# Own step lists for the first five and the last iterations of a software-pipelined gated block

### What does this kernel compute?

```python
x = x + tanh(g_xattn) * xattn(layernorm(x), ctx)
    # q = x@Wq+bq, k = y@Wk+bk, v = y@Wv+bv; 16 heads of 8; softmax; relu(out@W1+b1)@W2+b2
x = x + tanh(g_ffn) * ffn(layernorm(x))
    # h = rms(x)*n1; q,k = rms per head; causal softmax attention; @wo; first 32 channels of it zeroed
    # xf = rms(x)*n2; gate -> softmax -> top 2, renormalised
    # o0 = gelu(xf@e0_up)@e0_down          o1 = silu(xf@e1_w1)*(xf@e1_w2)@e1_down
    # o2 = gelu(gelu(gelu(xf@l1)@l2)@l3)@l4   o3 = gelu(gelu(xf@down)@up)@out
    # x + sum_e w_e * o_e, first 32 channels of the sum zeroed
```

### What does the change do?

Iterations 5 to 15 keep the table as it is. Iterations 0 to 4 (OPENING) and 16 to 20 (CLOSING) are replaced by a written list per engine, a step with its group behind the colon. Which steps come before and after the steady part does not change, only their order. The count of a PSUM bank's uses follows the new order, and a step that has to wait for several others waits in the order of their uses. The core of the diff:

```diff
+FILLING = 5
+OPENING = {
+    "PE": """
+        X.xv:0 X.xk:0 X.xnT:0 X.xq:0 X.s1.0.0:0 X.s1.0.1:0 X.s1.1.0:0 X.s1.1.1:0 X.s1.2.0:0 X.s1.2.1:0 X.s1.3.0:0
+        X.s1.3.1:0 X.nmT:0 X.xk:1 X.s2.0.0:0 X.s2.0.1:0 X.s2.1.0:0 X.xnT:1 X.s2.1.1:0 X.pv.0:0 X.s2.2.0:0 X.s2.2.1:0
+        X.pv.1:0 X.s2.3.0:0 X.pv.2:0 X.s2.3.1:0 X.xq:1 X.pv.3:0 X.xv:1 X.w1.0:0 X.w1.1:0 X.w2:0 X.s1.0.0:1 X.s1.0.1:1
+        X.s1.1.0:1 X.s1.1.1:1 S.hT:0 X.s1.2.0:1 X.s1.2.1:1 S.qk.0:0 S.qk.1:0 X.s1.3.0:1 X.s1.3.1:1 X.xk:2 X.nmT:1
...
+    "POOL": """
+        X.xb:0 X.xn:0 X.lo.k:0 X.lo.q:0 X.lo.k:1 X.xn:1 X.lo.q:1 S.hn:0 X.xb:1 S.xl:0 X.xn:2 S.lo.k:0 S.lo.q:0
+        X.lo.k:2 X.lo.q:2 X.xb:2 S.hn:1 X.xn:3 S.lo.k:1 S.lo.q:1 X.lo.k:3 X.lo.q:3 S.xf:0 S.xl:1 X.xb:3 S.hn:2 X.xn:4""",
+    "SP": """
+        X.load:0 X.load:1 X.puth.k:0 X.puth.q:0 X.putm.k:0 X.putm.q:0 X.nmD:0 X.puth.q:1 X.puth.k:1 X.putm.k:1
+        X.putm.q:1 X.load:2 X.nmD:1 S.puth.k:0 S.puth.q:0 S.putm.k:0 S.putm.q:0 X.puth.k:2 X.puth.q:2 X.putm.k:2
...
+CLOSING = {
...
+        S.s2.1.1:15 S.pv.0:15 S.s2.2.0:15 S.s2.2.1:15 S.pv.1:15 S.s2.3.0:15 S.s2.3.1:15 S.pv.2:15 S.pv.3:15 M.e0.up:14
+        M.e3.out:14 S.wo:15 M.e2.l3:14 M.e0.out:14 M.e2.out:14 S.xfT:15 M.e1.out:14 S.gate:15 M.e3.down:15 M.e2.l1:15
+        M.e1.w1:15 M.e3.up:15 M.e2.l2:15 M.e3.out:15 M.e0.up:15 M.e2.l3:15 M.e1.w2:15 M.e0.out:15 M.e2.out:15
+        M.e1.out:15""",
...
+def sequence(engine):
+
+    for word in OPENING[engine].split():
+        word, _, g = word.partition(":")
+        yield key_of(word), int(g)
+    for t in range(FILLING, GROUPS):
+        for key in ORDER[engine]:
+            yield key, t - LATE_BY[engine, key]
+    for word in CLOSING[engine].split():
+        word, _, g = word.partition(":")
+        yield key_of(word), int(g)
...
         def run(eng, name, emit):
-            for t in range(LAST + 1):
-                for key in ORDER[name]:
-                    if active(name, key, t):
-                        emit(Now(t, name, key), *key)
+            for key, g in sequence(name):
+                emit(Now(key, g), *key)
```

More of the change, by code:

```diff
@@ L97 @@
 }
+FILLING = 5
[5 more added lines that the diff above has]
+        X.s1.1.0:1 X.s1.1.1:1 S.hT:0 X.s1.2.0:1 X.s1.2.1:1 S.qk.0:0 S.qk.1:0 X.s1.3.0:1 X.s1.3.1:1 X.xk:2 X.nmT:1
+        X.s2.0.0:1 S.tk:0 S.tq:0 X.s2.0.1:1 X.s2.1.0:1 X.s2.1.1:1 X.pv.0:1 X.s2.2.0:1 X.xnT:2 X.s2.2.1:1 X.s2.3.0:1
+        X.pv.1:1 X.pv.2:1 X.s2.3.1:1 X.xq:2 X.pv.3:1 S.v:0 S.s1.0.0:0 S.s1.0.1:0 X.xv:2 X.w1.0:1 S.s1.1.0:0 X.w1.1:1
+        S.s1.1.1:0 S.s1.2.0:0 X.w2:1 X.s1.0.0:2 X.s1.0.1:2 S.s1.2.1:0 S.s1.3.0:0 S.s1.3.1:0 X.s1.1.0:2 X.s1.1.1:2
+        S.nmT:0 S.hT:1 X.s1.2.0:2 X.s1.2.1:2 S.qk.0:1 S.qk.1:1 X.s1.3.0:2 X.s1.3.1:2 S.s2.0.0:0 S.s2.0.1:0 S.s2.1.0:0
+        X.nmT:2 S.s2.1.1:0 S.pv.0:0 S.s2.2.0:0 S.s2.2.1:0 S.pv.1:0 X.xk:3 S.s2.3.0:0 S.pv.2:0 S.s2.3.1:0 S.tk:1 S.tq:1
+        X.s2.0.0:2 S.pv.3:0 X.s2.0.1:2 X.s2.1.0:2 X.xnT:3 X.s2.1.1:2 X.pv.0:2 X.s2.2.0:2 X.s2.2.1:2 X.s2.3.0:2
+        X.pv.1:2 X.xq:3 X.pv.2:2 X.s2.3.1:2 S.wo:0 X.pv.3:2 S.v:1 S.s1.0.0:1 S.s1.0.1:1 X.xv:3 X.w1.0:2 S.s1.1.0:1
+        S.xfT:0 S.s1.1.1:1 X.w1.1:2 M.e2.l1:0 S.s1.2.0:1 X.w2:2 S.s1.2.1:1 X.s1.0.0:3 M.e3.down:0 X.s1.0.1:3 M.e2.l2:0
+        M.e3.up:0 S.gate:0 M.e1.w1:0 S.s1.3.0:1 S.hT:2 S.s1.3.1:1 X.s1.1.0:3 M.e1.w2:0 S.nmT:1 X.s1.1.1:3 S.qk.0:2
+        X.s1.2.0:3 X.s1.2.1:3 X.s1.3.0:3 S.qk.1:2 X.s1.3.1:3 S.s2.0.0:1 S.s2.0.1:1 X.nmT:3 S.s2.1.0:1 S.s2.1.1:1
+        X.xk:4 S.s2.2.0:1 S.pv.0:1 S.s2.2.1:1 S.pv.1:1 S.s2.3.0:1 X.s2.0.0:3 S.tq:2 S.tk:2 X.s2.0.1:3 S.s2.3.1:1""",
+    "ACT": """
+        X.hi.k:0 X.xnT:0 X.hi.q:0 X.xv:0 X.nmT:0 X.hi.k:1 X.s2.0.0:0 X.s2.0.1:0 X.s2.1.0:0 X.xnT:1 X.s2.1.1:0
+        X.s2.2.0:0 X.s2.2.1:0 X.s2.3.0:0 X.s2.3.1:0 X.hi.q:1 X.w1.0:0 X.w1.1:0 X.xv:1 S.hT:0 S.qk.0:0 S.qk.1:0 S.sq:0
+        X.hi.k:2 X.nmT:1 X.s2.0.0:1 S.hi.k:0 S.hi.q:0 X.s2.0.1:1 X.s2.1.0:1 X.s2.1.1:1 X.s2.2.0:1 X.xnT:2 X.s2.2.1:1
+        X.s2.3.0:1 X.s2.3.1:1 X.hi.q:2 S.v:0 X.w1.0:1 X.xv:2 X.w1.1:1 S.nmT:0 S.hT:1 S.qk.0:1 S.qk.1:1 S.sq:1
+        S.s2.0.0:0 S.s2.0.1:0 X.nmT:2 S.s2.1.0:0 S.s2.1.1:0 S.s2.2.0:0 S.s2.2.1:0 X.hi.k:3 S.s2.3.0:0 S.s2.3.1:0
+        S.hi.k:1 S.hi.q:1 X.s2.0.0:2 X.s2.0.1:2 X.xnT:3 X.s2.1.0:2 X.s2.1.1:2 X.s2.2.0:2 X.s2.2.1:2 X.s2.3.0:2
+        X.hi.q:3 X.s2.3.1:2 S.ss:0 S.v:1 X.w1.0:2 X.xv:3 S.xfT:0 X.w1.1:2 M.e2.l1:0 M.e3.down:0 M.e2.l2:0 M.e3.up:0
+        M.e1.w1:0 S.hT:2 S.nmT:1 S.ge:0 S.qk.0:2 S.qk.1:2 S.sq:2 S.s2.0.0:1 X.nmT:3 S.s2.0.1:1 S.s2.1.0:1 X.hi.k:4
+        S.s2.1.1:1 S.s2.2.0:1 S.s2.2.1:1 S.s2.3.0:1 X.s2.0.0:3 X.s2.0.1:3 S.hi.k:2 S.s2.3.1:1 S.hi.q:2 X.s2.1.0:3
+        X.s2.1.1:3 X.s2.2.0:3 X.s2.2.1:3 X.s2.3.0:3 X.s2.3.1:3 X.xnT:4 X.hi.q:4 M.e0.up:0 S.ss:1 M.e2.l3:0 X.w1.0:3
+        X.w1.1:3 S.xfT:1 M.e2.l1:1 X.xv:4 M.e1.w1:1 M.e3.down:1 S.v:2 S.hT:3 S.nmT:2 S.qk.0:3""",
+    "DVE": """
+        X.ln:0 X.r.q:0 X.r.k:0 X.s1.0.0:0 X.s1.0.1:0 X.s1.1.0:0 X.s1.1.1:0 X.s1.2.0:0 X.s1.2.1:0 X.s1.3.0:0 X.s1.3.1:0
+        X.nm:0 X.r.k:1 X.ln:1 X.pv.0:0 X.pv.1:0 X.pv.2:0 X.pv.3:0 X.at:0 X.r.q:1 X.w2:0 S.ln:0 X.s1.0.0:1 X.s1.0.1:1
+        X.s1.1.0:1 X.s1.1.1:1 X.s1.2.0:1 X.s1.2.1:1 X.s1.3.0:1 X.s1.3.1:1 X.nm:1 S.qkn:0 X.ln:2 S.r.k:0 X.r.k:2
+        S.r.q:0 X.pv.0:1 X.pv.1:1 X.pv.2:1 X.r.q:2 X.pv.3:1 X.at:1 S.s1.0.0:0 S.s1.0.1:0 S.s1.1.0:0 S.s1.1.1:0
+        S.s1.2.0:0 X.w2:1 S.ln:1 X.s1.0.0:2 S.s1.2.1:0 S.s1.3.0:0 S.s1.3.1:0 S.nm:0 X.s1.0.1:2 X.s1.1.0:2 X.ln:3
+        X.s1.1.1:2 X.s1.2.0:2 X.s1.2.1:2 X.s1.3.0:2 X.s1.3.1:2 X.nm:2 S.qkn:1 S.pv.0:0 S.pv.1:0 X.r.k:3 S.pv.2:0
+        S.r.k:1 S.pv.3:0 S.r.q:1 S.at:0 X.pv.0:2 X.pv.1:2 X.pv.2:2 X.r.q:3 S.wo:0 S.fin:0 X.pv.3:2 X.at:2 S.s1.0.0:1
+        S.s1.0.1:1 S.s1.1.0:1 S.s1.1.1:1 S.s1.2.0:1 X.w2:2 X.s1.0.0:3 S.ln:2 S.s1.2.1:1 X.s1.0.1:3 X.ln:4 S.gate:0
+        S.g1:0 S.s1.3.0:1 S.s1.3.1:1 S.nm:1 X.s1.1.0:3 M.e1.w2:0 X.s1.1.1:3 X.s1.2.0:3 X.s1.2.1:3 X.s1.3.0:3
+        X.s1.3.1:3 X.nm:3 S.qkn:2 X.r.k:4 S.pv.0:1 S.pv.1:1 S.g2:0 S.r.k:2 S.pv.2:1 S.r.q:2 X.pv.0:3 S.pv.3:1 S.at:1
+        X.pv.1:3 X.pv.2:3 M.e3.out:0 X.pv.3:3 S.wo:1 X.r.q:4 X.at:3 S.s1.0.0:2 S.s1.0.1:2 M.e0.out:0 M.e2.out:0
+        M.e1.out:0 S.s1.1.0:2 S.s1.1.1:2 S.s1.2.0:2 S.fin:1""",
+    "POOL": """
[4 more added lines that the diff above has]
+        X.putm.q:1 X.load:2 X.nmD:1 S.puth.k:0 S.puth.q:0 S.putm.k:0 S.putm.q:0 X.puth.k:2 X.puth.q:2 X.putm.k:2
+        X.putm.q:2 X.load:3 S.nmD:0 X.nmD:2 S.puth.k:1 S.puth.q:1 S.putm.k:1 S.putm.q:1 X.puth.q:3 X.puth.k:3
+        X.putm.q:3 X.putm.k:3 X.load:4 S.nmD:1 X.nmD:3 S.puth.k:2 S.puth.q:2 S.putm.k:2 S.putm.q:2 X.puth.k:4
+        X.putm.k:4 X.puth.q:4""",
+}
@@ new lines @@
+CLOSING = {
+    "PE": """
+        S.pv.2:12 M.e3.out:11 X.s2.1.0:14 X.s2.1.1:14 S.pv.3:12 X.pv.0:14 X.s2.2.0:14 X.pv.1:14 X.s2.2.1:14
+        X.s2.3.0:14 M.e0.up:11 X.xnT:15 X.s2.3.1:14 X.pv.2:14 S.wo:12 X.pv.3:14 X.xq:15 M.e2.l3:11 S.s1.0.0:13
+        S.s1.0.1:13 M.e0.out:11 M.e2.out:11 M.e1.out:11 S.s1.1.0:13 X.w1.0:14 S.s1.1.1:13 X.w1.1:14 S.s1.2.0:13
+        S.xfT:12 X.s1.0.0:15 X.w2:14 X.xv:15 S.s1.2.1:13 M.e2.l1:12 M.e1.w1:12 S.s1.3.0:13 S.s1.3.1:13 M.e3.down:12
+        S.gate:12 X.s1.0.1:15 S.v:13 X.s1.1.0:15 S.hT:14 S.nmT:13 X.s1.1.1:15 X.s1.2.0:15 X.s1.2.1:15 S.qk.0:14
+        S.qk.1:14 X.s1.3.0:15 X.s1.3.1:15 M.e2.l2:12 X.nmT:15 M.e3.up:12 S.s2.0.0:13 M.e1.w2:12 S.s2.0.1:13
+        S.s2.1.0:13 S.s2.1.1:13 S.s2.2.0:13 X.s2.0.0:15 S.pv.0:13 S.pv.1:13 S.s2.2.1:13 S.tq:14 X.s2.0.1:15 S.tk:14
+        S.pv.2:13 S.s2.3.0:13 S.s2.3.1:13 M.e3.out:12 X.s2.1.0:15 S.pv.3:13 X.pv.0:15 X.s2.1.1:15 X.s2.2.0:15
+        M.e1.out:12 X.s2.2.1:15 X.s2.3.0:15 X.pv.1:15 M.e0.up:12 X.s2.3.1:15 X.pv.2:15 S.wo:13 X.pv.3:15 M.e2.l3:12
+        S.s1.0.0:14 S.s1.0.1:14 M.e0.out:12 M.e2.out:12 S.v:14 X.w1.0:15 S.s1.1.0:14 X.w1.1:15 S.s1.1.1:14 S.s1.2.0:14
+        S.xfT:13 X.w2:15 M.e2.l1:13 M.e3.down:13 S.s1.2.1:14 S.s1.3.0:14 M.e1.w1:13 M.e3.up:13 S.gate:13 S.s1.3.1:14
+        M.e2.l2:13 S.nmT:14 S.hT:15 S.qk.0:15 S.qk.1:15 M.e1.w2:13 S.s2.0.0:14 S.s2.0.1:14 S.s2.1.0:14 S.s2.1.1:14
+        S.pv.0:14 S.s2.2.0:14 S.s2.2.1:14 S.pv.1:14 S.tk:15 S.s2.3.0:14 S.s2.3.1:14 S.pv.2:14 S.tq:15 S.pv.3:14
+        M.e0.up:13 M.e2.l3:13 M.e3.out:13 M.e0.out:13 S.wo:14 S.s1.0.0:15 S.v:15 S.s1.0.1:15 M.e2.out:13 M.e1.out:13
+        S.s1.1.0:15 S.xfT:14 S.s1.1.1:15 M.e2.l1:14 S.s1.2.0:15 S.gate:14 S.s1.2.1:15 S.s1.3.0:15 M.e1.w1:14
+        S.s1.3.1:15 M.e3.down:14 S.nmT:15 M.e2.l2:14 M.e3.up:14 S.s2.0.0:15 M.e1.w2:14 S.s2.0.1:15 S.s2.1.0:15
+        S.s2.1.1:15 S.pv.0:15 S.s2.2.0:15 S.s2.2.1:15 S.pv.1:15 S.s2.3.0:15 S.s2.3.1:15 S.pv.2:15 S.pv.3:15 M.e0.up:14
+        M.e3.out:14 S.wo:15 M.e2.l3:14 M.e0.out:14 M.e2.out:14 S.xfT:15 M.e1.out:14 S.gate:15 M.e3.down:15 M.e2.l1:15
+        M.e1.w1:15 M.e3.up:15 M.e2.l2:15 M.e3.out:15 M.e0.up:15 M.e2.l3:15 M.e1.w2:15 M.e0.out:15 M.e2.out:15
+        M.e1.out:15""",
+    "ACT": """
+        S.qk.1:14 S.sq:14 M.e2.l2:12 X.nmT:15 M.e3.up:12 S.s2.0.0:13 S.ge:12 S.s2.0.1:13 S.s2.1.0:13 S.s2.1.1:13
```

(58 more changed lines are left out.)

### Where does the old version spend its time?

The page is one execution under the profiler, slowest core; times in us unless marked ns, Lnnn a source line. Parts: engine busy times, 40 slices in busy tenths (PEclk is TensorE's granted clock), DMA queues, the critical chain, the costliest instruction groups (busy, mean ns, idle before and its releaser), DMA issues.

```text
span 1049.3 us, 30429 instructions
## 1 busy us (share of the span) xinstructions
PE 989.8 (94%) x12228; PEld 655.0 (62%) x12228; DVE 729.1 (69%) x1749; ACT 600.0 (57%) x835; POOL 332.7 (32%) x621
## 2 busy tenths in 40 slices
PE   3759799999999999999999999999999999999998
PEld 1436556757666665756766665766666575665565
DVE  3345778686877768686776868687777868666543
ACT  1324567566484747558474756748474765846444
POOL 6234362234224223323423232422422332131000
PEclk9976899999999999999999999999999999999999
DMA  5114041303121130402122040312113040202000
GB/s 164 31 51 111 19 110 29 111 19 99 38 73 50 46 93 19 110 29 74 50 65 73 24 115 19 94 44 70 53 41 97 20 111 13 63 12 62 12 12 11
DMA packets 68419, 61.33 MB, mean 58 GB/s; under 512 B 13109, under 2 KB 63925, under 8 KB 68149
## 3 DMA queue, kind: packets, MB, share of 16 engines
q1 hardware_dynamic: 68280, 59.39, 20.4%
HBM read 8.79 MB, written 4.19 MB: 12 GB/s over the span
## 4 chain that ended last, share of the span: by engine, by line
PE 85%; DVE 6%; ACT 5%; issue 3%; SPq 1%; DMA 0%; POOL 0%; DVEq 0%; ACTq 0%; POOLq 0%
PE psum L936 13%; PE psum L1031 11%; PE psum L1038 10%; PE psum L1050 10%; PE psum L923 6%; PE psum L907 6%; PE psum L887 5%; PE psum L874 4%; PE psum L973 3%; PE psum L991 3%; PE psum L979 3%; PE psum L1044 2%; PE psum L997 2%; PE psum L954 2%; ACT L589 2%
## 5 line engine op out<-in xcount | busy, mean ns | idle before, releaser
L695 DVE TENSOR_REDUCE nmaxS<-psum 128x8 f32<-128x1024 f32 x128 | 151.8, 1219 | 41.7 <-PE psum L887 41.4
L535 ACT ACTIVATE prob_x<-psum 77x1024 f32<-77x1024 f32 x128 | 125.3, 1017 | 54.1 <-PE psum L923 54.1
L1050 PE MATMUL psum<-xfT,lw 128*128 128x512 f32 x288 | 141.2, 609 | 1.7 <-ACT xfT L586 1.7
L535 ACT ACTIVATE prob_s<-psum 128x1024 f32<-128x1024 f32 x128 | 124.3, 1024 | 4.1 <-PE psum L887 3.9
L695 DVE TENSOR_REDUCE nmaxX<-psum 128x8 f32<-128x616 f32 x128 | 97.1, 794 | 34.0 <-PE psum L907 30.6
L1031 PE MATMUL psum<-lw,act_e 128*128 128x96 f32 x768 | 95.7, 278 | 0.0
L1031 PEld LDWEIGHTS psum<-lw,act_e 128*128 128x128 f32 x768 | 89.7, 192 | 6.1 <-issue 4.2
L856 DVE SCALAR_TENSOR_TENSOR fin<-psum,wts,fin 128x96 f32<-128x96 f32 x256 | 62.9, 309 | 35.4 <-PE psum L1031 33.2
L543 ACT ACTIVATE hx<-psum,b1e 128x512 f32<-128x512 f32 x32 | 22.0, 687 | 108.3 <-PE psum L973 108.3
L1050 PEld LDWEIGHTS psum<-xfT,lw 128*128 128x128 f32 x288 | 49.6, 189 | 45.8 <-issue 38.3
L887 PE MATMUL psum<-cw 64*64 64x256 bf16 x1024 | 77.8, 294 | 0.0
(11 more groups left out here) (164 smaller groups left out, 1973.9 us busy)
## 6 DMA issues: line engine op xcount, KB each, us to landing
stackTXq<-hiXq SPq DMA_DIRECT2D x48, 128.0 KB, 2.4
stackTSk<-hiSk SPq DMA_DIRECT2D x48, 128.0 KB, 2.5
stackTSq<-hiSq SPq DMA_DIRECT2D x48, 128.0 KB, 2.5
x_in<-x_rows SPq DMA_DIRECT2D x16, 256.0 KB, 3.1
stackTXq<-midXq SPq DMA_DIRECT2D x32, 128.0 KB, 2.4
stackTSk<-midSk SPq DMA_DIRECT2D x32, 128.0 KB, 2.8
stackTSq<-midSq SPq DMA_DIRECT2D x32, 128.0 KB, 2.4
result<-fin SPq DMA_DIRECT2D x16, 256.0 KB, 2.0
```

Of the source, the lines that this page charges most:

```text
L535: sc.activation(prob[stage][0:n, b % 2, u, :], src[0:n, :], ACT.Exp, scale=SCALE).then_inc(taken[stage, step], 1)
L695: dve.tensor_reduce(nmax[stage][:, b, :, 4 * u:4 * u + 4], src.rearrange("n (p c) -> n p c", p=2)[:, :, 0:4 * n] .rearrange("n p (i m) -> ...
L1050: ins = pe.matmul(dst[:, c * GT:(c + 1) * GT], w[:, c * P:(c + 1) * P], xfT[:], start=True, stop=True)
```

### How fast was the old version?

| | before |
|---|---|
| median time | 1049.65 us |
| profiled execution, its own time | 1051.16 us |
| its span in the profile | 1049.3 us |
| TensorE busy | 989.8 us (94%) |
| VectorE / ScalarE / GpSimd busy | 729.1 / 600.0 / 332.7 us |
| chain that ended last | 85% TensorE, 6% VectorE, 5% ScalarE |
| TensorE's waits up to 150 us, in total | 9.2 us for yT, 6.7 us for the first lower parts of q, 5.8 us for nmax_parts, 5.4 us for nmaxX |
| TensorE's longest waits from 850 us on | 2.4 us for attTS, 1.7 us for xfT, 1.7 us for act_e |

### What was predicted before the run?

The prediction took TensorE to bound the steady part, so savings at the ends pass straight into the time. It summed 3 (order) + 1.7 (clock) + 2 (drain) to about 7 us gained: 1043 us, between 1033 and 1051.

### What happened to the run time?

Change in run time: +0.87%.

The kernel became slower: 1059.96 us (median of four runs, 1058.06 to 1060.94) against 1050.42 us for the kernel before in the same comparison, a ratio of 1.0087 with a 95% interval of 1.0067 to 1.0107. The profiled execution took 1060.94 us, with a span of 1059.1 us.

A forecast was written before the change was run, and what follows sets the result against it.

The forecast's parts named there:

- Later steps of the next group come earlier between attention steps: Opening: later steps of the next X group come earlier between attention steps, gaining some 2 us more.
- The second group's load moves ahead of the first group's puts: Opening, SyncE: this earlier load should remove most of the second wait for yT, about 2 us.
- hn ahead of xb: Opening, GpSimd: hn of group 0 is made before xb of group 1, inside a 4.56 us wait, gaining 1 to 2 us.
- xb before xn and a load ahead of the first puts: Opening, counted against the gains: this order may hold up the first scores by about 2 us.
- The rival that had the early load hold back every put: Opening, SyncE: group 1's load delays group 0's puts, first chain some 5 us later, low clock longer, 1055 us; slower 0.12.
- A filled engine gets its clock back sooner: Opening, TensorE: four attention products brought forward to full clock give 3.4 us, at half a chance, counted as 1.7 us.
- The drain may shrink by 2 us: Closing: waits around 960 to 980 us and at the very end may shrink by 2 us.

### Why was the prediction wrong?

**The main cause.** All 9.85 us of the loss arise before the steady table starts (189.78 us against 179.93), 6.7 us of them as idle time of TensorE and 3.1 as the same products taking longer; the steady 661.6 us and the closing pass the shift on unchanged. Half of it, 4.93 us, is there when the steps ahead of the first self-attention scores are done: there the new order puts steps that nobody waits for yet onto in-order engines, in front of the chain that everything waits for. The other 4.92 us come behind, from the new order of the steps there; which of them make it stays open. With the old opening and the new closing the kernel took 1051.16 us against 1051.95 before. With only the part of the opening ahead of the first self-attention scores new it took 0.66% more than the kernel before, with only the part behind them new 0.42% more. With the early steps put back and the later ones left new it took 0.48% more, and the whole change 0.87%.

**"Later steps of the next group come earlier between attention steps, some 2 us more": this is the step that failed.** It took work that is moved forward for work that fills a gap, and set down nothing for what that work delays. TensorE did its list in order. The transpose of the second group's xn, moved ahead of the first attention product, waited 1.75 us for GpSimd while ready scores stood behind it, and took 1.1 us itself; the second group's q projection, moved ahead of the last attention product, took 2.08 us. X.w1 of the first group, the first step of its MLP, then started at 55.60 us instead of 50.66. With these steps put back alone it started at 52.78 us, and with the changed first steps of the other engines put back too at 50.67. The value projection of the self attention, put ahead of its first scores, moved these by 2.1 us, but it has to run in any case: with the later half alone new the steady table started at 185.25 us with that step ahead, and with the early steps and that step put back at 184.50. What had been gaps for these steps in the old order stayed idle: the wait for hn, the normed input of the self attention, is 4.56 us in the old trace and 4.41 in the new one.

**"The second group's load moves ahead of the first group's puts, which should remove most of the wait for yT (about 2 us)."** The wait went, the gain did not come. Behind the projection that had waited for yT stands the score step that waits for the copied maxima; its wait grew from 0.64 to 2.96 us, and from the transpose of the maxima to it there are 4.47 us in the old trace and 4.45 in the new one. The earlier x was of no use either: the new lists also put the lower part of the second group's k ahead of its statistics on VectorE, and ahead of its xn on GpSimd. VectorE, first the kernel before, then the changed one:

```profile
31.82 0.88 DVE L610 BATCH_NORM_STATS2 x_stat<-x_in 128x6 f32<-128x128 f32 x4 [2.22 <-DMA x_in<-x_rows]
```

```profile
33.87 0.54 DVE L796 SCALAR_TENSOR_TENSOR leftXk<-psum,ew,hiXk 128x308 f32<-128x308 f32 x1 [2.22 <-ACT hiXk L631]
34.33 0.86 DVE L724 BATCH_NORM_STATS2 x_stat<-x_in 128x6 f32<-128x128 f32 x4
```

The old wait for x became a wait for the high part of k, and xn of the second group was ready at 39.4 us instead of 36.9. So the transpose that was moved forward waited for an input that the same change had made later. By these rows, as an estimate, xn would have been ready at about 36.7 us with the statistics first, ahead of the 37.7 at which TensorE began to wait; no run tried that alone.

**"hn ahead of xb, inside a wait of 4.56 us: 1 to 2 us."** The gain was nothing, and the old trace had the rows to see it. GpSimd, first the kernel before, then the changed one:

```profile
59.11 1.26 POOL L419 TENSOR_TENSOR xb<-x_in,b2g 128x512 f32<-128x512 f32 x1 [4.69 <-DVE x L744]
60.49 0.19 POOL L440 TENSOR_SCALAR s_small<-s_mv 128x4 f32<-128x4 f32 x1
```

```profile
65.49 0.19 POOL L554 TENSOR_SCALAR s_small<-s_mv 128x4 f32<-128x4 f32 x1 [6.13 <-DVE s_mv L729]
```

VectorE ends the statistics s_mv at 60.40 us in the old run and at 65.40 in the new one, and GpSimd starts 0.09 us later in both. The old xb, over at 60.37, had fitted into the time in which GpSimd had to wait anyway.

**"xb before xn and a load ahead of the first puts may hold up the first scores by about 2 us."** The size was right, 2.04 us (24.88 against 22.84). But with these first steps alone put back the scores returned to 22.84 us and the kernel was as slow as ever, ratio 1.0091: the transpose of group 1 then waited 4.25 us instead of 1.75. A delay that the forecast took for its main risk was hidden behind the one that it counted as a gain. The rival that had the early load hold back every put, with the first chain some 5 us later and 1055 us, was right about the hold: the first put started at 12.85 us instead of 8.95. But at the first scores only 2.04 us were left in all, and they were not what made the kernel slower.

**"A filled engine gets its clock back sooner."** It was no fuller, and got the clock back later. TensorE ran at a granted clock of 0.50 through the whole window from 91 to 104 us, and the window from 117 to 130 us, 1.00 in the old run, is at 0.70. The opening's products took 136.77 us of TensorE instead of 133.64. The Trainium skill, "TensorE: Matmul & The Clock Gate", Part 1: The HAM clock gate, says that the throttled state is the default and that activity releases it. The trace agrees in that TensorE, busy for 6.61 of 13 us from 78 to 91 us, stood at 0.50 in the next window, was busy all of that one, and reads 0.89 in the one after it.

**"The drain may shrink by 2 us."** Traced, it went from 207.79 to 207.62 us; with the new closing alone the time fell by 0.14%, within 0.04 and 0.24%. The waits for attTS (2.4 us) and most of those for xfT went there, and waits for prob_s (2.4 us) came.

**What stays open.** The later half's loss, 4.92 us from the steps ahead of the first self-attention scores to the steady table, is 4.35 to 5.07 us in the traces of the four other kernels that keep the new order there, with the value projection ahead of the scores or put back. Its idle part, 2.4 us, is spread over TensorE's short waits for VectorE, ScalarE, GpSimd and a DMA, none of which ends more than 1.3 us in total in the changed kernel, and 2.6 us are products taking longer; which of the moved steps makes this was not tried. Differences of a microsecond or two between single traces say little here: one and the same opening order began the steady table at 179.93 us in one trace and at 178.41 in another.

### What carries over to other kernels?

In the filling of a software pipeline ask of each step that is moved forward on an in-order engine: is its input there, and is the step that it now precedes on the chain that sets the start of the steady part? A step whose input is late, or that precedes such a step, can add its wait and its length to the whole run, as the transpose's 1.75 us and the projection's 2.08 us did here; if the chain waits for something else in that time, nothing is added, as with the 2.04 us of the late first steps. Before counting the end of a wait as a gain, look which wait comes next: the one for yT gave way to one for the maxima, a late start to a wait for xn, each time with nearly the same end.

### What did the runs show of the hardware?

The clock column reads 1.00 for the first 52 us, but the attention products there take 1.93 us, as long as where the column reads 0.50 (1.93 us at 83.54 us in the kernel before) and not the 1.08 us of later; by these lengths the engine ran there at its half level, 1.2 GHz, which the column does not show. And the half-clock stretches do not fall in the same place in every run: one and the same kernel, the changed one with three steps put back, took 1055.0 us in four runs and 1060.2 to 1060.4 us in three of the six others, with mean granted clocks of 0.982 and 0.977. In the kernel with all early steps put back X.w2 of the first group, the second step of its MLP, took 3.78 us in the traced run against 2.05 in the run with the old opening, with X.w1, the first one, at 50.67 us in both. A change of half a per cent in such a start has to be judged by many runs or by the trace's order of steps, not by a single time.
